# A cross-attention and mixture-of-experts kernel: row stores issued two per attention batch, routing moved to other batches

### Which function is being tuned?

```python
x = x + tanh(g_xattn) * attention(layernorm(x), ctx, ctx)      # 16 heads, rotary positions
n = layernorm(x)
xn = n * (norm_scale * rsqrt(mean(n * n) + eps))               # rms_norm
scores = einsum('bsd,ed->bse', xn, w_router)
_, ids = top_k(scores, 2)
c = take_along_axis(softmax(scores), ids)
val, gate = split(einsum('bsd,ehd->bseh', xn, w_up))
y = einsum('bseh,edh->bsed', val * silu(gate), w_down)
x = x + tanh(g_ffn) * (n + sum(take(y, ids) * c))              # the skip is n
```

### Which lines change?

The eight stores of a chunk were issued as a burst at the first and second batch (u = 0 and 1) three chunks later. They are now issued two at a time: batches 0, 1 and 2 of chunk c - 2 at u = 1, 2 and 3, and batch 3 of chunk c - 3 at u = 0, each store after a given exponential of that batch. For this the routing of a chunk is placed earlier: its rows at u = 1 and 2 (before: 2 and 3), its transpose at u = 2 (3), its router at u = 3 (u = 0 of the next chunk), the choice of experts and the positions at u = 0 (1 and 2), and the slot numbers at u = 1 (3). Behind the loop 18 stores are left where 24 were. The waits that guard shared PSUM banks are moved with the work.

```diff
@@ -400,7 +400,7 @@
-            def scatter(c, batches):
+            def slots_ready(c):
@@ -408,11 +408,26 @@
                 apart(pool, p_apart)
-                for k in batches:
...
+            def scatter(c, k, kk):
...
+                if k == 0 and kk == 0:
+                    slots_ready(c)
+                nc.gpsimd.indirect_dma_start(
+                    out=slots_dram, out_offset=bass.IndirectOffsetOnAxis(ap=slu[:, c % 2, k, kk:kk + 1], axis=0),
+                    in_=xr[:, c % 2, k, kk, :], in_offset=None).then_inc(scattered[c % 2], 16)
...
+            def scatter_between(b, c, k):
...
+                for kk in range(2):
+                    pool.wait_ge(a_exp, 4 * b + 2 + 2 * kk)
+                    scatter(c, k, kk)
...
+            def scatter_rest(c, first):
...
+                for k in range(first, CH):
                     for kk in range(2):
-                        nc.gpsimd.indirect_dma_start(
-                            out=slots_dram, out_offset=bass.IndirectOffsetOnAxis(ap=slu[:, c % 2, k, kk:kk + 1], axis=0),
-                            in_=xr[:, c % 2, k, kk, :], in_offset=None).then_inc(scattered[c % 2], 16)
+                        scatter(c, k, kk)
@@ -442,24 +457,28 @@
                     if there(c - 3):
-                        scatter(c - 3, (0, 1, 2))
+                        scatter_between(b, c - 3, 3)
                 if u == 1:
...
                         power2(c - 1)
-                    if there(c - 3):
-                        scatter(c - 3, (3,))
-                if u == 2 and there(c + 2):
-                    rotate_k(c + 2)
+                    if there(c - 2):
+                        scatter_between(b, c - 2, 0)
+                if u == 2:
+                    if there(c + 2):
+                        rotate_k(c + 2)
+                    if there(c - 2):
+                        scatter_between(b, c - 2, 1)
                 if u == 3:
+                    if there(c - 2):
+                        scatter_between(b, c - 2, 2)
                     if there(c + 2):
...
                         power(c + 3)
-            scatter(NCH - 3, (0, 1, 2))
+            scatter_rest(NCH - 3, 3)
             power2(NCH - 1)
-            scatter(NCH - 3, (3,))
-            scatter(NCH - 2, range(CH))
-            scatter(NCH - 1, range(CH))
+            scatter_rest(NCH - 2, 0)
+            scatter_rest(NCH - 1, 0)
@@ -608,15 +627,13 @@
                     high(c + 2, 1, PR)
-                if u == 3 and there(c - 1) and c < NCH:
+                if u == 2 and there(c - 1) and c < NCH:
                     rows(c - 1, (2, 3))
...
                     exponent(b, 2)
-                if u == 2 and there(c - 1):
-                    rows(c - 1, (0, 1))
                 if real(b - 1):
                     attended(b - 1)
-                if u == 1 and there(c - 2):
+                if u == 0 and there(c - 2):
                     expert_exp(c - 2)
@@ -624,7 +641,9 @@
                     transposed_ctx(c + 2, PR)
-                if u == 3 and there(c - 1):
+                if u == 1 and there(c - 1):
+                    rows(c - 1, (0, 1))
+                if u == 2 and there(c - 1):
                     rows_transposed(c - 1)
@@ -939,59 +958,57 @@
                     maximum(b + 2, 1)
+                if u == 0 and there(c - 2):
+                    choose_values(c - 2)
                 if u == 1 and there(c - 2):
-                    choose_values(c - 2)
-                if u == 2 and there(c - 2):
-                    choose_masks(c - 2)
+                    probabilities(c - 2, 0)
+                    place_rows(c - 2)
                 if real(b - 1):
...
                     shift(c + 2)
-                if u == 2 and there(c - 2):
-                    choose_sum(c - 2)
-                if u == 3 and there(c - 2):
-                    place_rows(c - 2)
+                if u == 1 and there(c - 2):
+                    probabilities(c - 2, 1)
+                    place(c - 2)
                 if real(b - 1):
...
                     remainder(c + 2, 1, PR)
+                if u == 0 and there(c - 2):
+                    choose_experts(c - 2)
                 if u == 1 and there(c - 2):
-                    choose_experts(c - 2)
+                    probabilities(c - 2, 2)
+                    place_numbers(c - 2)
                 if real(b + 2):
                     maximum(b + 2, 2)
-                if u == 3 and there(c - 2):
-                    place(c - 2)
-                if u == 2 and there(c - 2):
-                    probabilities(c - 2, 0)
-                if u == 0 and there(c + 3):
+                if u == 0 and there(c - 2):
+                    choose_masks(c - 2)
+                if u == 1 and there(c - 1):
+                    scales2(c - 1)
+                if u == 2 and there(c + 3):
                     statistics(c + 3)
...
                     last_rows()
+                if u == 0 and there(c - 2):
+                    choose_sum(c - 2)
                 if real(b + 2):
                     maximum(b + 2, 3)
-                if u == 2 and there(c - 2):
-                    probabilities(c - 2, 1)
                 if u == 3 and there(c + 3):
                     widen(c + 3)
-                if u == 3 and there(c - 2):
-                    place_numbers(c - 2)
-                    probabilities(c - 2, 2)
                 if real(b - 1):
                     add_attention(b - 1)
-                if u == 2 and there(c - 2):
+                if u == 0 and there(c - 2):
                     take_positions(c - 2)
-                if u == 0 and there(c - 2):
-                    take_scores(c - 2)
+                if u == 3 and there(c - 1):
+                    take_scores(c - 1)
                 if real(b - 1):
...
                     statistics2(c - 1)
-                if u == 1 and there(c - 1):
-                    scales2(c - 1)
                 if u == 1 and there(c + 2):
@@ -1113,6 +1130,8 @@
                     pe.wait_ge(d_rq, n + 1)
+                if n >= 3:
+                    pe.wait_ge(a_nT, n - 2)
                 mm(ps[:, :], wqk_sb[:, 2, :], ka[:, :], start=True, stop=False)
@@ -1120,8 +1139,6 @@
                     pe.wait_ge(d_rk, n + 1)
-                if n >= 3:
-                    pe.wait_ge(a_nT, n - 2)
                 for k in range(CH):
@@ -1171,9 +1188,9 @@
                 c, u = b // CH, b % CH
+                if u == 3 and there(c - 1):
+                    pe.wait_ge(d_sc, c)
                 if u == 0 and there(c - 2):
-                    pe.wait_ge(d_sc, c - 1)
-                if u == 2 and there(c - 2):
                     pe.wait_ge(d_tp, c - 1)
@@ -1199,7 +1216,8 @@
                 pe.wait_ge(a_xn, c + 1)
-                pe.wait_ge(d_rk, min(c + 4, NCH))
+                pe.wait_ge(d_rq, min(c + 4, NCH))
+                pe.wait_ge(d_rk, min(c + 3, NCH))
                 pe.wait_ge(a_v, min(c + 3, NCH))
@@ -1293,11 +1311,11 @@
                     transposes_ctx(c + 2, PR)
+                if u == 2 and there(c - 1):
+                    transpose_rows(c - 1)
                 if u == 3 and there(c - 1):
-                    transpose_rows(c - 1)
+                    router(c - 1, b)
                 if u == 0 and there(c - 2):
-                    router(c - 2, b)
-                if u == 2 and there(c - 2):
                     positions(c - 2, b)
```

### Where does the old version spend its time?

The page is one execution under the profiler, slowest core; times in us unless marked ns, Lnnn a source line. Parts: engine busy times, 40 slices in busy tenths (PEclk is TensorE's granted clock), DMA queues, the critical chain, the costliest instruction groups (busy, mean ns, idle before and its releaser), DMA issues.

```text
span 506.0 us, 13078 instructions
## 1 busy us (share of the span) xinstructions
PE 404.6 (80%) x3788; PEld 269.0 (53%) x3789; DVE 314.1 (62%) x1126; ACT 257.4 (51%) x578; POOL 201.6 (40%) x196
## 2 busy tenths in 40 slices
PE   7488888897979799897986305999999999999800
PEld 3234454464635446464644203877777877878600
DVE  6387688687877878976854421555555555555435
ACT  3323566684847658574644202555655555565300
POOL 4361223041572816544435570334343444444410
PEclk9867898998989989996966555999999999999965
DMA  6431415053485404132001032222122211221069
GB/s 173 111 81 40 132 35 136 21 135 105 127 247 133 133 8 123 51 94 79 29 19 35 32 97 60 60 59 59 54 55 58 55 53 51 62 58 32 21 203 295
DMA packets 53317, 43.14 MB, mean 85 GB/s; under 512 B 7778, under 2 KB 50023, under 8 KB 53271
## 3 DMA queue, kind: packets, MB, share of 16 engines
q1 hardware_dynamic: 46838, 32.40, 23.9%
q0 software_dynamic: 4416, 8.63, 5.3%
q10 hardware_dynamic: 2016, 1.52, 1.2%
HBM read 18.45 MB, written 11.75 MB: 60 GB/s over the span
## 4 chain that ended last, share of the span: by engine, by line
PE 58%; DVE 12%; issue 8%; DMA 7%; ACT 6%; POOL 5%; SPq 3%; ACTq 1%; POOLq 0%; DVEq 0%
PE bank L1360 10%; PE bank L1338 9%; PE bank L1340 9%; PE bank L1350 5%; POOL slots_dram L413 4%; PE bank L1164 4%; DVE nmx L749 3%; ACT pt L525 3%; PE bank L1085 2%; DMA yl<-result_dram 2%; PE bank L1197 2%; DMA ks<-parts 2%; PE bank L1108 2%; PE bank L1151 2%; PE bank L1181 2%
## 5 line engine op out<-in xcount | busy, mean ns | idle before, releaser
L469 POOL DMA_INDIRECT result_dram<-ys,yi x72 | 70.7, 982 | 107.9 <-ACT ys L666 104.8
L749 DVE TENSOR_REDUCE nmx<-bank 128x4 f32<-128x512 f32 x128 | 85.1, 676 | 7.4 <-PE bank L1138 6.9
L525 ACT ACTIVATE pt<-bank 128x512 f32<-128x512 f32 x128 | 72.6, 596 | 17.6 <-PE bank L1151 16.2
L413 POOL DMA_INDIRECT slots_dram<-xr,slu x64 | 62.9, 982 | 44.8 <-DVE xr L884 27.7
L1036 DVE TENSOR_TENSOR hh<-sg,bank 128x352 f32<-128x352 f32 x72 | 37.6, 522 | 57.0 <-PE bank L1340 47.0
L1360 PEld LDWEIGHTS bank<-wf_sb,hT 128*128 128x128 f32 (+1 forms) x432 | 56.8, 190 | 20.8 <-issue 16.7
L1360 PE MATMUL bank<-wf_sb,hT 128*128 (+1 forms) x432 | 60.9, 277 | 1.8 <-DVE hT L1046 1.8
L1164 PE MATMUL bank<-pt,v 128*9 128x128 f32 x1024 | 53.6, 290 | 9.8 <-ACT pt L525 8.8
L666 ACT ACTIVATE ys<-bank,yc 128x128 f32<-128x128 f32 x72 | 26.4, 367 | 61.0 <-PE bank L1360 52.4
L395 POOL TENSOR_TENSOR parts<-r,parts 128x512 bf16<-128x512 f32 x16 | 18.5, 1159 | 95.6 <-ACT parts L512 95.6
L1338 PE MATMUL bank<-wf_sb,xT 128*128 x144 | 56.4, 474 | 0.0
(11 more groups left out here) (161 smaller groups left out, 733.3 us busy)
## 6 DMA issues: line engine op xcount, KB each, us to landing
qs<-parts SPq DMA_DIRECT2D x48, 128.0 KB
ks<-parts SPq DMA_DIRECT2D x42, 128.0 KB
xs<-slots_dram SPq DMA_DIRECT2D x72, 66.0 KB, 1.8
yl<-result_dram SPq DMA_DIRECT2D x8, 512.0 KB, 5.8
wf_sb<-in_wup SPq DMA_DIRECT2D x8, 352.0 KB
x_sb<-in_x SPq DMA_DIRECT2D x8, 256.0 KB, 4.0
ctx_sb<-in_ctx_in SPq DMA_DIRECT2D x8, 256.0 KB, 4.3
out<-x_sb SPq DMA_DIRECT2D x8, 256.0 KB, 4.5
```

The source lines that it names most:

```text
L413: nc.gpsimd.indirect_dma_start(out=slots_dram, out_offset=bass.IndirectOffsetOnAxis(ap=slu[:, c % 2, k, kk:kk + 1], axis=0), in_=xr[:, c % ...
L469: nc.gpsimd.indirect_dma_start(out=result_dram, out_offset=bass.IndirectOffsetOnAxis(ap=yi[:, r:r + 1], axis=0), in_=ys[:, r, :], in_offse ...
L525: nc.scalar.activation(pt[:, 4 * g:4 * g + 4, :], STB[g % 2][:, :].rearrange("p (h s) -> p h s", h=4), ACT.Exp, scale=SCORE_SCALE).then_in ...
L749: nc.vector.tensor_reduce(nmx[:, b % 2, at:at + 4], SB[g % 2][:, :].rearrange("p (h s) -> p h s", h=4), AX.X, ALU.max, negate=True).then_i ...
```

### What were the times without the change?

| | |
|---|---|
| time, median of 3 runs | 507.44 us (506.7 to 507.91) |
| profiled execution: time, span | 507.88 us, 506.0 us |
| PE, DVE, ACT, POOL busy | 404.6, 314.1, 257.4, 201.6 us |
| indirect stores of rows (L413) | 64, 62.9 us in all, the last started at 303.8 us |
| share of the chain that ended last: L413 | 4% |

### What did the forecast say?

GpSimd's indirect stores, 1.26 us apart, were taken to set the end of the stretch behind the loop. Gains of 10.5 plus 2 minus 1, about 11.5 us off 507.4, gave 496 us, range 489.5 to 502.5.

### Faster or slower?

The edit cost 0.62% of the run time.

The changed kernel took 508.62 us (median of 31 runs, 506.54 to 513.99) where the kernel before took 506.41 us (31 runs), a ratio of 1.0062 (95% interval 1.0042 to 1.0083): slower by 0.6%. The profiled execution has a span of 508.4 us.

The account below looks back on a forecast made before the run.

Parts of the forecast that it names:

- VectorE's price for the routing: Inside the attention loop: VectorE already busy 23.60 of 30 us, routing crowded into two of four batches; 1 us taken back.
- The rival named in the prediction: Inside the loop: crowded batches make TensorE wait for VectorE, 12 to 14 us, ending about 509 us; slower had chance 0.07.
- The tail: From the last attention batch to the first expert tile: six fewer GpSimd stores and shorter waits, 10.5 us off.
- The 1 us earlier start: Behind the loop: GpSimd would begin about 1 us sooner, within the 10.5 us taken for that stretch.
- the shorter waits: Behind the loop: GpSimd would wait less between chunks, the last chunk's rows coming 9 to 10 us sooner; within the 10.5 us.
- a stall on a landing: Inside the loop: store bursts caused a 3.44 us landing that held the rows; its removal was worth 1 to 3 us.

### Why was the prediction wrong?

**The main cause.** The prediction gave 496 us and the change took 508.62. The new order would have gained about as much as was forecast, though elsewhere than forecast, and lost it to a collision of two engines that the order brought about. GpSimd now waits for the slot numbers that VectorE makes, issues two stores and goes on to its rotation of the keys, two tensor operations of 1.28 us each; VectorE has just reached its own rotation of the queries. VectorE then stands until GpSimd's second operation is done: 2.87 to 3.61 us for an operation of 0.68 us in four chunks, 1.75 in a fifth. With one wait added that lets GpSimd rotate only behind VectorE, and nothing else changed, the same kernel took 494.15 us, 0.979 of the kernel before (0.969 to 0.988). Moving GpSimd's rotation ahead of two stores in the kernel before, and so into the way of a small operation of VectorE, with no routing moved, made that one take 513.95 us, 1.019 (1.009 to 1.029).

**The step that failed: VectorE's price for the routing.** The prediction took 1 us back because VectorE was "already busy 23.60 of 30 us". A busy share says how full an engine is; it does not say which of its operations can run beside which of another engine's. The routing cost far more, and in two ways. Taken away from the changed kernel, the collision gave back 14.5 us (508.62 less 494.15). The crowding itself gave back about 6: with the matmuls for the slot positions moved behind the output projection, so that TensorE no longer stood at them waiting for VectorE's masks, the time fell to 502.91 us, and with both edits to 488.1.

**The rival named in the prediction had the size of the crowding right, and not the rest.** It said that in the crowded batches TensorE would wait for VectorE, 2 us in each of six or seven chunks, 12 to 14 us in all, and end at 509 us; all that could end slower had a chance of 0.07. In the profiled executions the first two batches of each four, into which the routing was moved, did get 11.5 us longer over six chunks (73.1 to 84.6 us), and still 10.1 with the rotations apart. What neither the forecast nor the rival had is the third batch, out of which routing was moved: it got 13.6 us shorter over the six chunks with the rotations apart (60.5 to 46.9 us), and with the collision 2.2 us longer (62.7). So the rival's 509 us came out by luck: the crowding did not eat the gain alone, the collision took the larger part of it.

**Why the collision cost more than the time VectorE stood.** VectorE lost 11.6 us in the ten operations of five chunks, and TensorE stood 8.6 us for them. Over the loop the projections took 5.9 us more than with the rotations apart, and 8.6 plus 5.9 is most of the 17.0 us by which the last exponential of the profiled execution came sooner without the collision. The low clock under the projections was not new: in the kernel before they took 19.1 us, as against 20.9 with the collision and 14.9 without. The collision kept that gain from showing.

**The tail: right sign, half the size.** The prediction took 10.5 us for the stretch behind the loop; it got 5.6 us shorter (34.7 to 29.1). Six stores were taken out, but the sixth of those moved into the loop waits for the last exponential itself, so five of them, 6.3 us at 1.26 us each, left the stretch. The 1 us earlier start and the shorter waits did not come: GpSimd again stood 3.9 us (4.3 before) for VectorE, now because the statistics of the last sequence came behind the routing of the chunk before.

**The loop's own gain was larger than forecast.** The prediction took 1 to 3 us for a stall on a landing. With the rotations apart, the loop ends 9.1 us sooner than in the kernel before (259.9 as against 269.0): the third and fourth batches of six chunks give 16.4 us, the first two cost 10.1, and the rest comes in the loop's last batches. The projections of the queries run at the full clock in four of the six chunks, before in one. That 494.15 us lies near the forecast 496 is so in part luck: the crowding was 10 us and not 1, the stretch behind the loop gave 6 us and not 10.5, and the relief of the later batches made up for both. That all of it is owed to the change, and none to the added wait, is not shown: the kernel before has a collision of its own, 3.1 us of VectorE's time at the masks, and a like wait there, with which it took 504.78 us, 0.996 (0.992 to 1.001), only moved that collision to the next operation. How much of the 9.1 us comes from spreading the stores and how much from the new places of the rows and of the routing was not told apart.

**Who stood for whom.** In all five chunks VectorE's long operation ended 0.55 to 0.56 us after GpSimd's last, about what it takes alone. The Trainium skill, in SBUF — State Buffer, sections Who interferes with whom and Summary: rules for kernel authors, says that a VectorE instruction with two inputs in SBUF contends with a GpSimd instruction that reads SBUF, and that the one that comes second is blocked entirely. The trace agrees as to the block. As to who is first it does not bear the Trainium skill out throughout: in three chunks VectorE's record starts first, by 0.14, 0.54 and 0.54 us (in the last at 212.62 us, GpSimd's first tensor operation at 213.16), and it was still VectorE that stood, through both operations (3.60 us in the last); spans on GpSimd are rough, so this order is not certain. In the chunk with 1.75 us GpSimd stood too: its second operation took 1.72 us beside VectorE's first, and VectorE's second then stood for it. An indirect store beside the rotation did not slow it: before, with a store from 204.61 to 205.64 us, VectorE's operation from 205.03 us took 0.68 us.

### What carries over to other kernels?

When work is moved in one engine's order, look at which operations of VectorE and GpSimd will now start from the same event: if both work on the on-chip memory (SBUF), one can stand until the other is done, and the trace shows that as a longer busy record, so compare minimum, median and maximum of each line and not only the idle times. Price a stall that reaches TensorE with the matmuls behind it at the lower clock, and put one wait on the engine that has slack where two such operations meet. See afterwards whether such a wait has taken the collision away or moved it to the next operation. A small net change may be a real gain and a new cost of the same size: here one added wait turned 0.6% slower into 2.1% faster.

### What did the runs show of the hardware that was not expected?

- VectorE's stand goes by GpSimd's operations and not by its own size: 128 by 4 elements took 2.20 us instead of 0.18, 128 by 512 took 3.60 instead of 0.68, both until the second of two back-to-back operations of GpSimd had ended. It is not always both: in the kernel before with GpSimd's rotation held behind the masks, an operation that started at 175.94 us, 0.02 us behind GpSimd's first, ended at 177.23, 0.05 us behind that first one's end.
- Not every stand costs: a small addition of VectorE took up to 1.82 us instead of 0.16 in the changed kernel, and giving that back, with the rotations already apart, changed nothing that shows (493.74 as against 494.15 us).
- The granted clock reacted to single waits inside a busy loop: over the window from 160 to 190 us it was 0.94 before, 0.83 after the change, and 1.00 with the rotations apart.
